# A recurrent state with exact arithmetic and a quantised feed-forward on 8 cores: pieces by signs per partition, weight parts on other engines, another order of copies, repeated products

## The chip, the cores and the metric

The kernel runs on the 8 cores of one Trainium2 chip, two dies of four. Each core has the engines TensorE (PE, with its weight loads PEld), VectorE (DVE), ScalarE (ACT), GpSimd (POOL) and SyncE (SP), which run their own queues in order and meet at semaphores. The metric is the device time of the slowest core in microseconds; lower is better.

## What is computed

Shapes: x is 128 rows of 32 steps of 128 features; cond is the first state.

```python
# recurrence over 32 steps
h_t = tanh(x_t @ Wx + b + h_{t-1} @ Wh)
# feed-forward on all states hs, with quantisation to 16 bits by the largest magnitude of the whole tensor
hs = act_qdq(hs)
up   = act_qdq(hs @ lpbq_dequant(w_up).T)      # weights to 4 bits in blocks of 32
gate = act_qdq(hs @ lpbq_dequant(w_gate).T)
gate = act_qdq(gate * fixed_qdq_u16(sigmoid(gate)))
o    = act_qdq(gate * up)
out  = x + o @ lpbq_dequant(w_down).T
```

The peaks are over all 128 rows, so every core computes the states and products of all rows for the peaks, and the output of its own 16 rows.

## The kernel before

The first block (`exact_and_plain`) does two things side by side. For its own 16 rows a core computes the first 11 steps (`EXACT`) so that each float32 sum is rounded as a fixed chain of additions would be. For this, x, h and the weights are cut into a high and a low piece. TensorE multiplies a diagonal matrix of the pieces (`x_diag`, `h_diag`; `spread` makes it from a mask, L264) with the whole weights `st_all`, after a large constant was added (`grid_bias`, L372, and L379 behind it): these are the grid products, L377. Then the low products (L386) take the weight parts `st_hh`, `st_hl` and `st_ll`, which are zero but for some groups of 32 partitions. ScalarE copies the grid (`copy_grid`, L526) and the low part (`copy_low`, L533). DVE makes prefix sums of the grid (`prefix_sums`, a scan, L789), ScalarE (for h, L546) or GpSimd (for x, L342) negates them, ScalarE makes the last bytes of x odd (`make_x_odd`, L539), and the three interleaved links are folded, h by DVE (L799), x by ScalarE row by row (`fold_x`, L557). DVE then evaluates tanh by a long row of small instructions (L823 to L902) and splits the new state (`split_state`, L781 to L783). TensorE selects quarters of it (L471), DVE spreads them into `h_diag`, and the next step goes on.

The x products of step t+1 are made in step t, in `X_ORDER`. Between them stands side work in 11 slots a step: first 32 plain steps of the recurrence for all rows (`plain`, steps 0 to 2, L407, L408, L568), then weights turned and tokens scaled (step 3), 48 tiles of the up and gate products for their peaks (steps 4 to 7, L432 on TensorE and L590 on ScalarE), then gate tiles (steps 8 to 10, L440, L598). There are two PSUM banks for the side work (`SIDE_BANKS`), so a tile waits for ScalarE's copy of the tile before the last.

The set-up of the first block on DVE, in order: the mask, constants, `select`, the pieces of x of step 0 (`input_pieces`, L756 and L760), their spread, the whole weights of x (`whole_weights`, L766 and L770), the split of the first state, the weight parts of x (`weight_parts`, L778), a second spread, the whole weights of h, then step 0 with the weight parts of h and the other pieces of x. ScalarE meanwhile writes zeros and ones (L638 to L649). The pieces are made by a copy or product to the rounding type fp32r on all partitions, followed by a subtraction on two groups of 32 partitions.

The second block (`feed_forward`) goes on with the other 21 own steps (`own_step`): two small products on TensorE (L1159, L1160), a tanh on ScalarE (L1200), one after the other. After each own step TensorE does repeated products whose result nobody reads (`keep_clock`, L1166) and one up tile (L1148); ScalarE does sigmoids and magnitudes of the gate, later copies of up tiles (L1213); DVE does the peak of gate times sigmoid and the products, L1299 to L1319. Then come the products of the core's own tokens, the second peak and the last product (L1192).

## Time and profile before

| | |
|---|---|
| median of 3 runs | 460.53 us (460.48 to 461.37) |
| profiled execution | 460.92 us |
| its span on the slowest core (core 4) | 458.9 us |
| spans of the 8 cores | 449.6 to 458.9 us |
| busy, share of the span | PE 71%, DVE 91%, ACT 83%, POOL 16% |

The profile's times are of one execution, on core 4 where no other core is named, in microseconds from the start of the span. The granted TensorE clock (PEclk) is a share of 2.4 GHz; 0.50 is 1.2 GHz. The shares of busy time are means over stages with different limits, and the stage tells which engine is waited for.

### The profile page before, as it was taken

What the parts mean: (1) busy time and instruction counts of PE and PEld (TensorE: products, weight loads), DVE (VectorE), ACT (ScalarE), POOL (GpSimd) and SP (SyncE); (2) the same over time, 40 slices, a digit from 0 to 9 for tenths busy, and PEclk for the clock granted to TensorE, in tenths of its full rate; (3) what the DMA queues carried; (4) which work ended last, traced back from release to release, by engine and by line L of the source; (5) the groups of instructions that cost most, each with busy time, mean ns of one, the idle gap of its engine ahead of it and who ended that gap; (6) DMA issues with size and microseconds to landing.
All of it is one profiled execution on the core that took longest, in us unless ns stands there. A gap on an engine that the chain in (4) does not pass through costs nothing. (4 is left out here: it accounts for less than half of the span.)

```text
span 458.9 us, 4655 instructions; the slowest of 8 cores (449.6 to 458.9 us)
## 1 busy us (share of the span) xinstructions
PE 327.1 (71%) x1490; PEld 239.9 (52%) x1490; DVE 418.9 (91%) x617; ACT 382.8 (83%) x752; POOL 73.5 (16%) x47
## 2 busy tenths in 40 slices
PE   2937867947854767956956966966875846789887
PEld 2926756846744543733733643653563622556556
DVE  8899999899999988699999899899989799895885
ACT  6688597797798498998997998998898999974871
POOL 0133140140113140140140140140110110000000
PEclk9988795987885597987996996996987986956998
DMA  8400000000000000000000000000000000000000
GB/s 208 145 1 1 0 1 0 1 1 1 1 0 0 0 2 1 0 0 1 0 1 0 1 0 1 2 1 0 0 2 1 0 1 0 1 0 1 0 0 23
DMA packets 1896, 4.59 MB, mean 10 GB/s; under 512 B 464, under 2 KB 1104, under 8 KB 1744
## 3 DMA queue, kind: packets, MB, share of 16 engines
q1 hardware_dynamic: 1872, 4.30, 3.4%
q8 instruction: 11, 0.18, 0.2%
q14 instruction: 13, 0.11, 0.1%
HBM read 4.04 MB, written 0.26 MB: 9 GB/s over the span
## 5 line engine op out<-in xcount | busy, mean ns | idle before, releaser
L557 ACT ACTIVATE x_links<-x_links 128x384 f32<-128x384 f32 x156 | 80.3, 551 | 0.0
L342 POOL TENSOR_SCALAR x_links<-x_links 128x1016 f32<-128x1016 f32 x22 | 34.9, 1588 | 281.8 <-DVE x_links L789 189.7
L799 DVE TENSOR_REDUCE h_sums<-h_links 128x8 f32<-128x3064 f32 x22 | 72.5, 3336 | 2.9 <-ACT h_links L546 2.8
L432 PE MATMUL side<-hs_all,wT 128*128 128x512 f32 x96 | 54.4, 681 | 26.2 <-ACT gate L590 26.2
L386 PE MATMUL x_prod<-x_diag,st_hh 128*128 128x256 f32 x88 | 39.6, 450 | 25.0 <-ACT x_grid_part L526 25.0
L789 DVE TENSOR_TENSOR_SCAN x_links<-keep,x_grid_part 128x1024 f32<-128x1024 f32 x22 | 50.3, 2286 | 1.6 <-ACT x_grid_part L526 1.6
L789 DVE TENSOR_TENSOR_SCAN h_links<-keep,h_grid_part 128x1024 f32<-128x1024 f32 x22 | 49.0, 2268 | 0.0
L533 ACT COPY x_links<-x_prod 128x512 f32<-128x512 f32 x44 | 37.8, 867 | 10.9 <-PE x_prod L386 9.9
L539 ACT ACTIVATE x_links<-x_links 128x512 int8<-128x512 uint8 x22 | 42.7, 1943 | 0.4
L372 PE MATMUL x_prod<-ones,bias_in 128*128 128x512 f32 x44 | 26.3, 597 | 21.7 <-DVE st_all L770 8.7
L590 ACT ACTIVATE gate<-side,scale 128x512 f32<-128x512 f32 x48 | 32.6, 697 | 9.5 <-PE side L432 9.2
L440 PE MATMUL side<-hs_all,wT 128*128 128x512 f32 x48 | 28.3, 713 | 16.8 <-ACT gate L598 16.8
L386 PEld LDWEIGHTS x_prod<-x_diag,st_hh 128*128 128x128 f32 x88 | 21.2, 241 | 36.1 <-ACT x_grid_part L526 30.8
L432 PEld LDWEIGHTS side<-hs_all,wT 128*128 128x128 f32 x96 | 18.9, 215 | 39.3 <-ACT gate L590 32.0
L264 POOL TENSOR_TENSOR x_diag<-mask,x_piece 128x2048 fp32r<-128x2048 f32 x10 | 36.4, 3645 | 7.1 <-issue 7.1
L546 ACT ACTIVATE h_links<-h_links 128x1016 f32<-128x1016 f32 x22 | 35.9, 1630 | 0.0
L557 ACT ACTIVATION_READ_ACCUMULATOR x_links<-x_links 128x1 f32 x156 | 35.6, 228 | 0.0
L264 DVE TENSOR_TENSOR h_diag<-mask,h_prod 128x1024 fp32r<-128x1024 f32 x22 | 25.8, 1213 | 10.4 <-PE h_prod L471 10.4
L533 ACT COPY h_links<-h_prod 128x512 f32<-128x512 f32 x44 | 34.6, 885 | 0.3 <-PE h_prod L386 0.3
L526 ACT ACTIVATE h_grid_part<-h_prod 128x512 f32<-128x512 f32 x44 | 25.2, 600 | 9.4 <-PE h_prod L379 9.4
L407 PE MATMUL side<-hs_all,wx 128*128 128x128 f32 x64 | 16.6, 347 | 22.2 <-ACT hs_all L568 22.2
L1148 PE MATMUL y<-hs_all,wT 128*128 128x512 f32 x48 | 30.7, 744 | 0.0
(197 smaller groups left out, 945.8 us busy)
## 6 DMA issues: line engine op xcount, KB each, us to landing
hs_all<-in_xT_all SPq DMA_DIRECT2D x1, 2048.0 KB, 12.3
gate<-in_w_ffn SPq DMA_DIRECT2D x1, 576.0 KB, 13.7
gate<-in_x_rep SPq DMA_DIRECT2D x1, 352.0 KB, 3.4
gate<-in_wx_rep SPq DMA_DIRECT2D x1, 256.0 KB, 3.6
gate<-in_wh_rep SPq DMA_DIRECT2D x1, 256.0 KB, 5.9
xT_own<-in_xT_own SPq DMA_DIRECT2D x1, 256.0 KB, 13.8
out<-o_sum SPq DMA_DIRECT2D x2, 128.0 KB, 1.7
wx<-in_wx SPq DMA_DIRECT2D x1, 64.0 KB, 3.6
```

Source lines behind the costliest of these rows:

```text
L264: return engine.tensor_tensor(diagonal(c, u)[:, :, rows, :], mask[:, :].unsqueeze(1).unsqueeze(1).broadcast_to(shape), quarters.unsqueeze( ...
L342: nc.gpsimd.tensor_scalar(minus_slots(c)[:, rows, 0:P - 1], prefix_slots(c)[:, rows, 0:P - 1], -1.0, 1.0, ALU.mult, ALU.mult).then_inc(neg ...
L386: last = nc.tensor.matmul(out[:, s], st[c][:, g, :], diagonals(c, u, g, b), start=False, stop=(st is st_ll), skip_group_check=True)
L432: nc.tensor.matmul(side[n % SIDE_BANKS][:, :], wT[:, j, m, :], token_chunk(c), start=True, stop=True).then_inc(y_ready, 1)
L533: nc.scalar.copy(bank_slots(low_slots(c), g), groups(bank)).then_inc(low_copied[c], 1)
L539: nc.scalar.activation(x_last_bytes(I8)[:, rows, late_links], x_last_bytes(U8)[:, rows, late_links], ACT.Copy, scale=-128.0).then_inc(x_ma ...
L546: nc.scalar.mul(minus_slots(c)[:, rows, 0:P - 1], prefix_slots(c)[:, rows, 0:P - 1], -1.0) \
L557: nc.scalar.activation(row, row, ACT.Copy, accum_out=xw[:, u, n:n + 1]).then_inc(x_rows_summed, 1)
L590: nc.scalar.activation(y_stage[:, i, :], side[n % SIDE_BANKS][:, :], ACT.Abs, scale=scale[:, HS:HS + 1]) \
L789: v.tensor_tensor_scan(links[c][:, rows, :].rearrange("p n (k a) -> p (n k) a", a=3)[:, :, 1], keep[:, :, :].rearrange("p n k -> p (n k)") ...
L799: return v.tensor_reduce(h_sums[:, rows], links[H][:, rows, 0:CHAIN - 1], AX.X, ALU.add)
L1148: nc.tensor.matmul(y[at % BANKS][:, :], weights, moving, start=True, stop=True).then_inc(tile_y, 1)
```

## The change

- `input_pieces` and `whole_weights` are each two instructions over all 128 partitions: a product with a sign per partition (`signs[:, c, 0]`, -1 where the low piece belongs), and a second one that multiplies the source by 0 or 1 (`signs[:, c, 1]`) and adds the first result. GpSimd writes `signs` with 16 instructions on 32 partitions; DVE waits for them ahead of the first pieces.
- `weight_parts` leaves DVE. ScalarE makes those of x (after its zeros), GpSimd those of h (first thing in its queue after the set-up, with a wait of its own until they are written). TensorE waits for one semaphore for each.
- ScalarE writes `ones` ahead of `select`. It copies the x grid banks 2 and 3 of step 0 directly after the low banks 0 and 1, ahead of `make_x_odd(0, 0)` and of its waits for `loaded` and `b_linked`; before, they came after these.
- TensorE repeats products into `h_prod[:, 0]` that nobody reads: 11 ahead of the first x product, and in the exact steps by the table `KEEP_CLOCK[t]` at three places: behind the two x grid banks, behind the first low product of x, and behind the second. Each place waits until ScalarE has copied all low banks of h of the step.
- In the feed-forward the number of repeats after own steps 0 to 8 is 4, 6, 6, 6, 13, 1, 1, 8, 1 (before: 4, 4, 4, 4, 5, 0, 0, 0 and none), the up tile of own step 7 moves to own step 8, and 30 instead of 20 repeats stand ahead of the wait for the own product.

```diff
+        KEEP_CLOCK = {t: (0, 0, 0) for t in range(EXACT)}
+        KEEP_CLOCK.update({t: (8, 0, 0) for t in range(1, PLAIN_STEPS)})
+        KEEP_CLOCK[FIRST_TILE_STEP] = (0, 15, 0)
+        KEEP_CLOCK.update({t: (9, 18, 0) for t in range(FIRST_TILE_STEP + 1, PEAK_STEP)})
+        KEEP_CLOCK[PEAK_STEP] = (14, 0, 14)
+        KEEP_CLOCK[PEAK_STEP + 1] = (4, 15, 0)
+        KEEP_CLOCK[PEAK_STEP + 2] = (24, 0, 0)
...
+            def weight_parts(c):
+                pool.wait_ge(whole_ready[c], 1)
+                pool.wait_ge(zeroed, ZEROS[c])
+                for st, s in PARTS_OF_WEIGHTS:
+                    nc.gpsimd.tensor_scalar(st[c][s], f(st_all[c][s]), -1.0, 1.0, ALU.mult, ALU.mult) \
+                        .then_inc(weights_ready[c], 1)
...
+            def keep_clock(t, place):
+                n = KEEP_CLOCK[t][place]
+                if n:
+                    pe.wait_ge(low_copied[H], G * (t + 1))
+                for _ in range(n):
+                    nc.tensor.matmul(h_prod[:, 0, :], bias_in[:, :], ones[:, :], start=True, stop=True)
...
                 if more_x:
                     for g in HALVES[0]:
                         x_grid(t + 1, g)
+                keep_clock(t, 0)
                 slot = GRID_SLOT + 1
                 side_work(t, slot)
-                for part, half in X_ORDER:
+                for n, (part, half) in enumerate(X_ORDER):
                     for g in half:
                         slot += 1
                         side_work(t, slot)
                         if more_x:
                             (x_low if part else x_grid)(t + 1, g)
+                        if n == 0 and g == half[0]:
+                            keep_clock(t, 1)
+                    if n == 0:
+                        keep_clock(t, 2)
...
-            for part in (x_grid, x_low):
-                for g in HALVES[0]:
+            act.wait_ge(whole_ready[X], 1)
+            act.wait_ge(zeroed, ZEROS[X])
+            for st, s in PARTS_OF_WEIGHTS:
+                nc.scalar.mul(st[X][s].rearrange("p g k -> p (g k)"), f(st_all[X][s]).rearrange("p g k -> p (g k)"), -1.0) \
+                    .then_inc(weights_ready[X], 1)
+            for part, half in ((x_grid, HALVES[0]), (x_low, HALVES[0]), (x_grid, HALVES[1])):
+                for g in half:
                     part(0, g)
             make_x_odd(0, 0)
...
             def input_pieces(units):
-                setup(v.tensor_copy(x_piece[:, :, units, :], x_rep[:, :, units, :]))
+                setup(v.tensor_scalar(x_piece[:, :, units, :], x_rep[:, :, units, :], signs[:, 0, 0:1], None, ALU.mult))
                 settle()
-                for q in (1, 3):
-                    s = slice(K * q, K * q + K)
-                    v.tensor_tensor(x_piece[s, :, units, :], x_rep[s, :, units, :], f(x_piece[s, :, units, :]),
-                                    ALU.subtract).then_inc(x_ready, 1)
+                v.scalar_tensor_tensor(out=x_piece[:, :, units, :], in0=x_rep[:, :, units, :], scalar=signs[:, 0, 1:2],
+                                       in1=f(x_piece[:, :, units, :]), op0=ALU.mult, op1=ALU.add).then_inc(x_ready, 1)
...
-    EARLY_UPPER_STEPS = (0, 1, 2, 3, 5, 6, 7)
+    EARLY_UPPER_STEPS = (0, 1, 2, 3, 5, 6, 8)
...
-    KEEP_CLOCK = [4 * (i < MAGNITUDE_STEPS) + 5 * (i not in EARLY_UPPER_STEPS) for i in range(BANKS + 1)]
+    KEEP_CLOCK = (4, 6, 6, 6, 13, 1, 1, 8, 1)
...
-            keep_clock(20, z_own)
+            keep_clock(30, z_own)
```

In the order fences the left column is the line in the file of that version. DVE in the set-up, from the weight parts of x to the first x scan, before:

```order
L778 TENSOR_SCALAR st_hh<-st_all 32x512
L778 TENSOR_SCALAR st_ll<-st_all 32x512
L778 TENSOR_SCALAR st_hl<-st_all 64x512
L264 TENSOR_TENSOR x_diag<-mask,x_piece 128x4x256
L766 TENSOR_SCALAR st_all<-gate 128x512
L770 SCALAR_TENSOR_TENSOR st_all<-gate,st_all 32x512 x2
L264 TENSOR_TENSOR h_diag<-mask,h_prod 128x4x256 x2
L778 TENSOR_SCALAR st_hh<-st_all 32x512
L778 TENSOR_SCALAR st_ll<-st_all 32x512
L778 TENSOR_SCALAR st_hl<-st_all 64x512
L789 SCALAR_TENSOR_TENSOR x_links<-keep,x_grid_part 128x1024 x2
```

The same place now:

```order
L269 TENSOR_TENSOR x_diag<-mask,x_piece 128x4x256
L810 TENSOR_SCALAR st_all<-gate,signs 128x512
L812 SCALAR_TENSOR_TENSOR st_all<-gate,signs,st_all 128x512
L269 TENSOR_TENSOR h_diag<-mask,h_prod 128x4x256 x2
L824 SCALAR_TENSOR_TENSOR x_links<-keep,x_grid_part 128x1024 x2
```

The six weight parts are gone, and the two subtractions on 32 partitions are one instruction on 128.

TensorE in step 5, from the end of the second x grid bank to the third pair of tiles (`side` is a tile, each of which the trace shows as two passes), before:

```order
L379 MATMUL x_prod<-ones,bias_out 128x512
L432 MATMUL side<-hs_all,wT 128x512 x2
L386 MATMUL x_prod<-x_diag,st_hh 128x256
L386 MATMUL x_prod<-x_diag,st_hl 128x256
L386 MATMUL x_prod<-x_diag,st_ll 128x256
L386 MATMUL x_prod<-x_diag,st_hh 128x256
L386 MATMUL x_prod<-x_diag,st_hl 128x256
L386 MATMUL x_prod<-x_diag,st_ll 128x256
L432 MATMUL side<-hs_all,wT 128x512 x2
```

The same place now:

```order
L408 MATMUL x_prod<-ones,bias_out 128x512
L437 MATMUL h_prod<-ones,bias_in 128x512 x9
L469 MATMUL side<-hs_all,wT 128x512 x2
L415 MATMUL x_prod<-x_diag,st_hh 128x256
L415 MATMUL x_prod<-x_diag,st_hl 128x256
L415 MATMUL x_prod<-x_diag,st_ll 128x256
L415 MATMUL x_prod<-x_diag,st_hh 128x256
L415 MATMUL x_prod<-x_diag,st_hl 128x256
L415 MATMUL x_prod<-x_diag,st_ll 128x256
L437 MATMUL h_prod<-ones,bias_in 128x512 x18
L469 MATMUL side<-hs_all,wT 128x512 x2
```

Nine repeats stand ahead of the first pair of tiles, and 18 ahead of the second.

TensorE after own step 4, with own steps 5 to 8, before:

```order
L1166 MATMUL y<-ones,bias_in 128x256 x5
L1159 MATMUL z_own<-xT_own,wx 128x16
L1160 MATMUL z_own<-hs_own,wh 128x16
L1148 MATMUL y<-hs_all,wT 128x512
L1159 MATMUL z_own<-xT_own,wx 128x16
L1160 MATMUL z_own<-hs_own,wh 128x16
L1148 MATMUL y<-hs_all,wT 128x512
L1159 MATMUL z_own<-xT_own,wx 128x16
L1160 MATMUL z_own<-hs_own,wh 128x16
L1148 MATMUL y<-hs_all,wT 128x512
L1159 MATMUL z_own<-xT_own,wx 128x16
L1160 MATMUL z_own<-hs_own,wh 128x16
```

The same place now:

```order
L1200 MATMUL y<-ones,bias_in 128x256 x13
L1193 MATMUL z_own<-xT_own,wx 128x16
L1194 MATMUL z_own<-hs_own,wh 128x16
L1200 MATMUL y<-ones,bias_in 128x256
L1182 MATMUL y<-hs_all,wT 128x512
L1193 MATMUL z_own<-xT_own,wx 128x16
L1194 MATMUL z_own<-hs_own,wh 128x16
L1200 MATMUL y<-ones,bias_in 128x256
L1182 MATMUL y<-hs_all,wT 128x512
L1193 MATMUL z_own<-xT_own,wx 128x16
L1194 MATMUL z_own<-hs_own,wh 128x16
L1200 MATMUL y<-ones,bias_in 128x256 x8
```

The repeats after own step 4 are 13 instead of 5, one more stands in own steps 5 and 6, and the tile of own step 7 has made room for 8 repeats.

## Rows read from the trace of the kernel before

**Rows 1.** Waits of DVE: engine, line, waited for, us, times, longest.
```profile
DVE h_diag L264 <- PE h_prod L471: 10.4, 6, 3.7
DVE x_links L1319 <- ACT up_abs L1213: 5.1, 1, 5.1
DVE h_sums L799 <- ACT h_links L546: 2.8, 3, 1.4
DVE z L823 <- ACT x_links L557: 2.3, 4, 1.3
```

**Rows 2.** Timeline of PE, step 5: start, us, engine, line, operation, tiles, [idle before].
```profile
197.68 1.88 PE L432 MATMUL side<-hs_all,wT 128*128 128x512 f32 x4
202.37 0.58 PE L386 MATMUL x_prod<-x_diag,st_hh 128*128 128x256 f32 x1 [2.81 <-ACT x_grid_part L526]
...
209.46 3.37 PE L432 MATMUL side<-hs_all,wT 128*128 128x512 f32 x4 [5.45 <-ACT gate L590]
```

**Rows 3.** Stretches of core 4: stretch, us, busy of each engine, PEclk.
```profile
202.10:212.30 10.20, 4.48 (x11) 2.65 (x11) 10.03 (x6) 9.30 (x30) 1.87 (x1) 0.50 0.00 0
...
403.40:420.50 17.10, 16.74 (x42) 10.38 (x41) 15.01 (x12) 8.69 (x20) 0.41 (x1) 0.50 0.00 0
...
431.60:442.20 10.60, 10.58 (x26) 4.86 (x27) 10.53 (x6) 10.60 (x19) 0.00 (x0) 1.00 0.00 0
```

**Rows 4.** Waits of ACT from 173 to 182 us, step 4.
```profile
ACT gate L590 <- PE side L432: 1.9, 2, 1.0
```

**Rows 5.** Timeline of DVE at the start of step 5.
```profile
189.81 1.22 DVE L264 TENSOR_TENSOR h_diag<-mask,h_prod 128x1024 fp32r<-128x1024 f32 x1 [3.70 <-PE h_prod L471]
```

**Rows 6.** A stretch of core 0, columns as in rows 3.
```profile
402.00:420.00 18.00, 17.24 (x78) 10.59 (x78) 17.25 (x12) 13.19 (x31) 0.41 (x1) 1.00 0.00 1
```

**Rows 7.** Timeline of ACT among the own states, core 4.
```profile
416.52 0.27 ACT L1200 ACTIVATE hs_own<-z_own,b_col 128x16 f32<-128x16 f32 x1 [1.71 <-PE z_own L1160]
...
422.48 0.27 ACT L1200 ACTIVATE hs_own<-z_own,b_col 128x16 f32<-128x16 f32 x1 [0.45 <-PE z_own L1160]
```

**Rows 8.** Timeline of DVE, set-up, step 0 and start of step 1.
```profile
7.17 1.40 DVE L770 SCALAR_TENSOR_TENSOR st_all<-gate,st_all 32x512 fp32r<-32x512 f32 x2
...
9.19 0.41 DVE L778 TENSOR_SCALAR st_hh<-st_all 32x512 fp32r<-32x512 f32 x1
...
10.53 1.22 DVE L264 TENSOR_TENSOR x_diag<-mask,x_piece 128x1024 fp32r<-128x1024 f32 x1
...
21.04 2.29 DVE L789 TENSOR_TENSOR_SCAN x_links<-keep,x_grid_part 128x1024 f32<-128x1024 f32 x1 [1.58 <-ACT x_grid_part L526]
...
23.75 1.67 DVE L760 TENSOR_TENSOR x_piece<-gate,x_piece 32x640 fp32r<-32x640 f32 x2
25.45 4.47 DVE L789 TENSOR_TENSOR_SCAN h_links<-keep,h_grid_part 128x1024 f32<-128x1024 f32 x2
...
53.63 2.33 DVE L264 TENSOR_TENSOR h_diag<-mask,h_prod 128x1024 fp32r<-128x1024 f32 x2
```

**Rows 9.** Timeline of ACT in step 0.
```profile
15.92 0.89 ACT L533 COPY x_links<-x_prod 128x512 f32<-128x512 f32 x1 [3.67 <-PE x_prod L386]
...
38.06 1.05 ACT L526 ACTIVATE x_grid_part<-x_prod 128x512 f32<-128x512 f32 x2
...
50.73 0.37 ACT L568 ACTIVATE hs_all<-side,b_col 128x128 f32<-128x128 f32 x1 [0.80 <-PE side L408]
```

**Rows 10.** Groups of POOL: shapes, count, busy, mean ns, idle before.
```profile
L342 POOL TENSOR_SCALAR x_links<-x_links 128x1016 f32<-128x1016 f32 x22 | 34.9, 1588 | 281.8 <-DVE x_links L789 189.7 <-DVE h_links L789 92.1
```

**Rows 11.** Timeline of PE, products with constant operands.
```profile
36.74 0.63 PE L372 MATMUL x_prod<-ones,bias_in 128*128 128x512 f32 x1
37.17 0.63 PE L377 MATMUL x_prod<-x_diag,st_all 128*128 128x256 f32 x2
...
441.62 2.95 PE L1166 MATMUL z_own<-ones,bias_in 128*128 128x256 f32 x20
```

**Rows 12.** Waits of ACT from 403 to 422 us, own states.
```profile
ACT hs_own L1200 <- PE z_own L1160: 9.1, 7, 1.7
```

More of the change, by code:

```diff
@@ L158, in exact_and_plain @@
         unit = sb("unit", [P, 2])
+        signs = sb("signs", [P, 2, 2])
         w_deq = sb("w_deq", [P, 9, P])
@@ L207, in exact_and_plain @@
         setup_done = sem("setup_done")
-        whole_ready, weights_ready = [sem("wx_whole_ready"), sem("wh_whole_ready")], sem("weights_ready")
+        whole_ready = [sem("wx_whole_ready"), sem("wh_whole_ready")]
+        weights_ready = [sem("wx_parts_ready"), sem("wh_parts_ready")]
         x_ready = sem("x_ready")
@@ L234, in exact_and_plain @@
         units_set, ones_set, keep_ready = sem("units_set"), sem("ones_set"), sem("keep_ready")
+        signs_set = sem("signs_set")
         ZEROS = (4, 7)
+        LOW_QUARTERS = ((1, 3), (1, 2))
+        PARTS_OF_WEIGHTS = ((st_hh, slice(0, K)), (st_ll, slice(K, 2 * K)), (st_hl, slice(2 * K, P)))
         block = ctx.enter_context(nc.Block())
@@ L330, in _ @@
                 nc.gpsimd.memset(f(bias[0:1, :]), value).then_inc(biases_ready, 1)
+            for c in range(2):
+                for q in range(G):
+                    low = q in LOW_QUARTERS[c]
+                    for i, value in enumerate((-1.0 if low else 1.0, float(low))):
+                        nc.gpsimd.memset(signs[K * q:K * q + K, c, i:i + 1], -value if c else value) \
+                            .then_inc(signs_set, 1)
+            def weight_parts(c):
[4 more added lines that the diff above has]
+                        .then_inc(weights_ready[c], 1)
             def x_diagonal(u):
@@ L348, in share @@
                                                bass.bass_isa.ReduceOp.absmax).then_inc(peak_shared, 1)
+            weight_parts(H)
+            pool.wait_ge(weights_ready[H], len(PARTS_OF_WEIGHTS))
             for t in range(EXACT):
@@ L460, in _ @@
             pe.wait_ge(biases_ready, 2)
+            for _ in range(11):
+                nc.tensor.matmul(h_prod[:, 0, :], bias_in[:, :], ones[:, :], start=True, stop=True)
             pe.wait_ge(x_first_diag, 1)
-            pe.wait_ge(whole_ready[X], 2)
+            pe.wait_ge(whole_ready[X], 1)
             for g in HALVES[0]:
@@ L477, in _ @@
                 if t == 0:
-                    pe.wait_ge(weights_ready, 3)
+                    pe.wait_ge(weights_ready[X], 3)
                     for g in HALVES[0]:
@@ L483, in _ @@
                         x_grid(0, g)
-                    pe.wait_ge(whole_ready[H], 2)
+                    pe.wait_ge(whole_ready[H], 1)
                 if t:
@@ L496, in _ @@
                     side_work(t, 0)
-                    pe.wait_ge(weights_ready, 6)
+                    pe.wait_ge(weights_ready[H], 3)
                 side_work(t, GRID_SLOT)
@@ L637, in _ @@
             act.wait_ge(units_set, 2)
+            nc.scalar.copy(ones[:, :], unit[:, 1:2].broadcast_to([P, 512])).then_inc(ones_set, 1)
             nc.scalar.copy(select[:, :, :, :].rearrange("p e g k -> p (e g k)"),
                            unit[:, 0:1].broadcast_to([P, 2 * G * P])).then_inc(zeroed, 1)
-            nc.scalar.copy(ones[:, :], unit[:, 1:2].broadcast_to([P, 512])).then_inc(ones_set, 1)
             for c in (X, H):
@@ L657, in _ @@
                 more_x = t + 1 < EXACT
-                if t == 0:
-                    for g in HALVES[1]:
-                        x_grid(0, g)
-                else:
+                if t:
                     side_work(t, 0)
@@ L754, in input_pieces @@
             def input_pieces(units):
[L756 removed]
+                setup(v.tensor_scalar(x_piece[:, :, units, :], x_rep[:, :, units, :], signs[:, 0, 0:1], None, ALU.mult))
                 settle()
[L758 to L761 removed]
+                v.scalar_tensor_tensor(out=x_piece[:, :, units, :], in0=x_rep[:, :, units, :], scalar=signs[:, 0, 1:2],
+                                       in1=f(x_piece[:, :, units, :]), op0=ALU.mult, op1=ALU.add).then_inc(x_ready, 1)
             def whole_weights(c):
                 dve.wait_ge(w_loaded[c], 16)
[L766 removed]
+                setup(v.tensor_scalar(st_all[c][:, :, :], w_rep[c][:, :, :], signs[:, 1, 0:1], None, ALU.mult))
                 settle()
[L768 to L778 removed]
+                v.scalar_tensor_tensor(out=st_all[c][:, :, :], in0=w_rep[c][:, :, :], scalar=signs[:, 1, 1:2],
+                                       in1=f(st_all[c][:, :, :]), op0=ALU.mult, op1=ALU.add).then_inc(whole_ready[c], 1)
             def split_state(h):
@@ L1007, in _ @@
             dve.wait_ge(x_loaded, 16)
+            dve.wait_ge(signs_set, 4 * G)
             input_pieces(slice(0, 1))
-            dve.wait_ge(x_ready, 2)
+            dve.wait_ge(x_ready, 1)
             spread(v, X, 0, f(x_piece[:, :, 0, first_rows]), first_rows).then_inc(x_first_diag, 1)
```

14 lines of the change are left out of this document (1 added, 13 removed).

## The prediction

> **What bounds the kernel now.** I read the views in this order: the cores, the waits of VectorE (DVE), the timelines of the set-up and of two step ends, and the granted TensorE clock by stretches.
>
> The profiled execution is 460.9 us for a span of 458.9 us, against a median of 460.53; the sum below is made against the span of core 4 and then carried to the median. The cores do not agree: core 0 does the same program in 449.6 us. The time is that of the slowest core.
>
> In the eleven exact steps DVE is the chain. It waits seldom: 10.4 us in six waits of the spread of the state over the diagonal (h_diag) for TensorE's select products, 2.8 us for ScalarE's negated h links and 2.3 us for ScalarE's folds of x; a wait of 5.1 us lies in the feed-forward [rows 1]. Each microsecond of DVE work ahead of the first step, and each of these waits, is a microsecond of the end, until ScalarE or TensorE becomes the later one.
>
> The waits for the select products come from the step before. ScalarE folds x for some 6 us there, and TensorE stands idle: in step 5 for 2.81 us and then for 5.45 us before the tiles at 209.46, whose four passes take 3.37 us where those at 197.68 took 1.88 [rows 2]. Its granted clock is 0.50 (1.2 GHz) from 202.1 to 212.3 [rows 3]. ScalarE waits for such slow tiles, in step 4 twice and 1.9 us in all [rows 4], finishes the step late, and TensorE reaches the next select late: 3.70 us of DVE wait at 189.81 [rows 5].
>
> In the feed-forward the own states run through TensorE and ScalarE by turns. Core 4 has the clock at 0.50 from 403.4 to 420.5, core 0 has it at 1.00 from 402 to 420 [rows 3, 6]. At the low level ScalarE waits 1.71 us for an own state, at the full one 0.45 [rows 7]. This is what core 0 is ahead by.
>
> **The set-up, on DVE.** (a) The weight parts leave DVE: three instructions that begin at 9.19, with the next work at 10.53, so 1.34 us, and the same three once more for the h weights. That is 2.68 us [rows 8]. (b) Two operations on 32 partitions become one on 128. A duration goes by the elements of a partition, so each pair costs half: 1.40 becomes 0.70 for the weights, twice, and 1.67 becomes 0.84 for the ten later units of x: 2.2 us [rows 8]. The pair for unit 0 has 64 elements and is not counted. (c) The wait of 1.58 us at 21.04 goes: ScalarE now copies x banks 2 and 3 before it makes the bytes odd, and no longer after it [rows 8]. Together DVE reaches the h scans of step 0 (25.45) 6.5 us earlier.
>
> Two prices are not in the trace. The product with a sign per partition replaces a conversion: at the least it costs nothing more; at the most it goes at the rate of the two-input operation, 0.70 us for 512 elements, that is 0.4 us more for 640. I take 0.1 us, since it reads one tensor like the conversion; the bound stays in the range. The sixteen sign writes on GpSimd lie under DVE's own first 4.8 us; from nothing to 16 times the 0.2 us of a small instruction, 3.2 us, starting at 1.7, they end at 4.9. So 0 to 0.1 us.
>
> **The parts on the other engines.** ScalarE has room: it is idle for 3.67 us before its first low copy of x [rows 9]. It copies 512 elements in 0.53 us (two in 1.05 us at 38.06), so three products are 1.6 us, and the low products of x can start once they are done, near 9.5 instead of behind DVE's spread. GpSimd takes 1.59 us for 1016 elements [rows 10], so 0.8 us each and 2.4 us for three; whole h weights stand near 10.6, the parts at 13, and the first low product of h is at 22 or later. Nobody waits for them.
>
> **What the set-up is worth at the end of step 0.** ScalarE's chain moves less than DVE's. Its first low copy (15.92, after a wait of 3.67) comes some 4.3 us earlier, but then three copies, two negations and eight folds follow, and it stands at 38.06 only 3.6 us earlier. From there to its last plain state (50.73) it needs 12.7 us [rows 9]. TensorE is then free at about 47.1, while DVE has the state at 45.0. The select ends and h_diag begins at 48.5 instead of 53.6 [rows 8]: **5.1 us** gained, 5.0 with the 0.1 us above, 1.4 us of the 6.5 turned into a new wait before h_diag in step 1. The eleven repeats ahead of all this start when the ones are written, now ScalarE's first copy and so near 2.7 us, and take 0.43 us each at 1.2 GHz (the product at 36.74 and the next one's start at 37.17) [rows 11], so they end by 7.5, before the whole x weights at 7.7. They cost nothing and leave a warm clock.
>
> **The repeats in the exact steps.** At 2.4 GHz one costs half of 0.43, 0.22 us. The nine and the 18 of step 5 are 2.0 and 3.9 us, in gaps of 2.81 and 5.45 us [rows 2]; the 15 of step 4 are 3.2 us in a gap like the second. They fit with 0.8 to 1.9 us left, nothing waits behind them, and ScalarE's 1.9 us a step [rows 4] go. Of the 10.4 us of waits for the select I count: step 5 loses 1.9 of its 3.7; the other five, 6.7 us together, are 1.3 us in the mean and vanish. That is 10.4 - 1.8 = **8.6 us**. Of the 2.8 us for the negated links 0.8 us goes (step 9, where ScalarE starts the step earlier); the rest lies in step 4, whose first half stays slow because step 3 gets no repeats. The 2.3 us for the folds stay. After step 10 ScalarE's late gate tiles are a little faster: 0.3 us. Sum here **9.7 us**, from 0 (the clock falls all the same) to 14 (all waits of the group go).
>
> **The feed-forward.** ScalarE's waits for own states from 403 to 422 are 9.1 us in seven [rows 12]. At the full clock the first two vanish, because ScalarE has sigmoids to do there, and the five others become 0.45: 9.1 - 2.3 = 6.8 us less. The 13 repeats after own step 4 cost 0.14 to 0.15 us each (2.95 us for twenty) [rows 11], 1.9 us in a gap of that length. The one or eight in steps 5 to 8 lengthen these by 0.1 to 0.2 us, 0.4 us together. So **6.4 us**. DVE's wait of 5.1 us [rows 1] shrinks with it, and its own chain then ends 0.3 us after the states, which I leave inside the rounding. Ten more repeats ahead of the own product lie in an idle stretch: nothing.
>
> **Sum.** 5.0 + 9.7 + 6.4 = 21.1 us: span 437.8, and 460.5 - 21.1 = **439.4 us**. A check from the other side: core 0 has no tail loss. Its gain is 5.0 and about 8 of the waits, 449.6 - 13 = 436.6 us. The slowest core is then no longer far from the fastest.
>
> **Rivals.**
> 1. *The repeats carry part of the way.* After 18 repeats 1.5 us idle remain, after 8 in steps 1 and 2 some 4 us. If the clock still falls in half of the places, half of 9.7 and half of 6.4 are lost: 447.5 us. For it: the cores differ now although they run the same instructions, so the fall hangs on small things. Against it: the longest idle time that is left is short beside the gaps of today.
> 2. *More goes than I count.* The waits for negated links and folds go too, 4.3 us more: 435.1 us. For it: a core with a warm clock copies the h banks earlier. Against: step 3 is left as it is.
> 3. *A chip that gives less clock to busy cores.* All eight cores now feed TensorE nearly without a break. If that lowers the full level to 13/16, dense stretches take 1.23 times as long: own steps 16 times 0.3, the 24 passes of the gate products 2.4, the step ends 2.2, together 9.4 us: 448.8 us. Against it stands the stretch 431.6 to 442.2, with TensorE busy 10.58 of 10.60 us, on every core in its own time near this one, and a clock of 1.00 [rows 3]. The Trainium skill's page "TensorE: Matmul & The Clock Gate", Part 1, says that a die with three or more cores in dense matmuls is held at 13/16 of the clock. By that rule this change would lose about 9 us of its gain; the row speaks against it for as long as 10.6 us.
> 4. *Slower: the repeats themselves run at the low level.* The queue of TensorE is in order, so the tiles stand behind them. At 0.43 us, 27 repeats hold it for 11.6 us where 8.3 are idle: 3.3 us in each of steps 5 to 7, 1.3 in step 4, 3.0 in step 8, 1.8 in step 9, so 16 us; and 25 or so repeats more among the own states at 0.21 us, 5.3 us. Against the 5.0 us of the set-up that is 16 us more: 477 us. It decides from about 7 us of lateness on. Against it: the slow stretch of step 5 begins at 202.1 [rows 3], 2.5 us after TensorE's last work at 199.6 [rows 2], and the first nine repeats would start before that, at full clock.
> 5. *The clock does nothing, only the set-up counts:* 455.5 us.
>
> **The numbers.** The forecast has 0.55, the rivals in their order 0.20, 0.12, 0.06, 0.04 and 0.03. The predicted time is the forecast's, 439.4. The range reaches to rivals 1 and 2 with the bounds of the unknown prices, 434 to 448 us, which leaves out 0.13. A difference of 0.2% (0.9 us) is about what a measurement of this kernel can tell from none. Faster: all cases but the fourth, less a small rest for a cancellation, 0.95; within 0.2%: 0.01; slower 0.04.
>
> **What will show it.** The scan of h in step 0 begins near 19 us instead of 25.45, and no 1.58 us wait stands before the second scan of x; h_diag of step 1 waits by 1 to 1.5 us. The gate tile waits of ScalarE shrink from 1.9 to some 0.3 us in steps 4 to 9, with the slow stretches there gone or cut. The clock is 1.00 through all own states on every core, and own states follow each other in 1.3 us on all of them. The spans of the cores lie within 4 us instead of 9.3. The prediction is wrong if the tiles stand behind repeats (TensorE busy, ScalarE waiting), if the granted clock shows a third level, or if DVE waits before h_diag stay above 5 us in sum.

## The result, and the profile after

The changed kernel takes 445.7 us (median of 4 runs, 444.5 to 459.6) against 460.8 us on the same chip: a ratio of 0.9666, 95% interval 0.9618 to 0.9714. A second set of runs (after_again, below) gave 0.9654 (0.9632 to 0.9676). The forecast was 439.4 in a range of 434 to 448. So the time lies in the range, 5 us above the value (by the profiled execution; 6 by the median). Now and then the cores of one die or pair are disturbed in an execution, as in the one of 459.6 us; ratios leave such runs out, and traces are read on another core.

The profiled execution took 444.5 us. The cores of the kernel after, span and mean granted clock:

```profile
core 5: 442.7 us, clock 0.893
core 6: 439.6 us, clock 0.915
core 7: 440.5 us, clock 0.919
```

The slowest and the fastest core are 3.1 us apart, where they were 9.3. The waits of DVE on core 5, for comparison with [rows 1]:

```profile
engine line waited for: us in total, times, longest us
DVE h_diag L269 <- PE h_prod L510: 4.6, 3, 1.8
...
DVE h_sums L834 <- ACT h_links L590: 2.6, 3, 1.2
DVE z L858 <- ACT x_links L601: 2.1, 3, 1.3
```

h_diag waits 4.6 us where it waited 10.4; the waits for negated links (2.6 us for 2.8) and folds (2.1 for 2.3) are nearly as before. The timeline of DVE, core 5, to be laid beside [rows 5, 8] (start, duration, and in brackets the idle time before it):

```profile
10.09 0.75 DVE L812 SCALAR_TENSOR_TENSOR st_all<-gate,signs,st_all 128x512 fp32r<-128x512 f32 x1
...
17.92 0.85 DVE L802 TENSOR_SCALAR x_piece<-gate,signs 128x640 fp32r<-128x640 f32 x1
18.80 2.04 DVE L804 SCALAR_TENSOR_TENSOR x_piece<-gate,signs,x_piece 128x640 fp32r<-128x640 f32 x1
20.77 2.28 DVE L824 TENSOR_TENSOR_SCAN h_links<-keep,h_grid_part 128x1024 f32<-128x1024 f32 x1
...
48.92 2.32 DVE L269 TENSOR_TENSOR h_diag<-mask,h_prod 128x1024 fp32r<-128x1024 f32 x2
...
82.10 1.22 DVE L269 TENSOR_TENSOR h_diag<-mask,h_prod 128x1024 fp32r<-128x1024 f32 x1 [1.75 <-PE h_prod L510]
...
183.24 2.35 DVE L269 TENSOR_TENSOR h_diag<-mask,h_prod 128x1024 fp32r<-128x1024 f32 x2 [1.84 <-PE h_prod L510]
```

The second x scan has no wait ahead of it. The h scan of step 0 begins at 20.77, 4.7 us earlier and not 6.5; h_diag of step 1 at 48.92 instead of 53.63, again 4.7. A step later DVE waits 1.75 us for select (82.10), so not all of this is kept. On cores 0 to 4 and 6 the wait comes in step 1 already, 0.5 to 2.1 us long. In the step of [rows 5] the wait went from 3.70 to 1.84, as forecast. GpSimd beside the pieces, core 5:

```profile
12.70 0.61 POOL L356 TENSOR_SCALAR st_hh<-st_all 32x512 fp32r<-32x512 f32 x1 [9.68 <-issue]
13.39 2.47 POOL L356 TENSOR_SCALAR st_ll<-st_all 32x512 fp32r<-32x512 f32 x1
15.94 2.48 POOL L356 TENSOR_SCALAR st_hl<-st_all 64x512 fp32r<-64x512 f32 x1
18.50 1.69 POOL L369 TENSOR_SCALAR x_links<-x_links 128x1016 f32<-128x1016 f32 x1
```

The same weight part takes 0.61 us while DVE still spreads h, and 2.47 beside a DVE scan (DVE scans x from 13.02 to 18.00), and DVE's second piece takes 2.04 us beside GpSimd's negation. Below, its free price is 0.88. The two engines hold each other up. The Trainium skill's page "SBUF — State Buffer", section "SBUF: two separate sides", says that DVE and GpSimd shut each other out of a shared port pair for a whole instruction, when DVE's is in a two-port mode, or has two SBUF inputs and GpSimd's reads SBUF; these rows agree: the part of 2.47 us ends at 15.86, its own 0.6 us behind the end of the first scan near 15.3.

ScalarE's waits on core 5: first those for tiles at the same place of step 4 as [rows 4], which is now 168.3 to 177.3 us, then those for the nine own states (the sixth to the fourteenth) of [rows 12], now 392 to 403 us:

```profile
ACT gate L634 <- PE side L469: 0.3, 2, 0.2
```

```profile
ACT hs_own L1234 <- PE z_own L1194: 2.1, 5, 0.5
```

1.9 became 0.3 us, and 9.1 in seven became 2.1 in five: the first two vanish and the five others are 0.45 at most, as forecast. TensorE in the step of [rows 2], the nine and the 18 repeats of step 5:

```profile
193.85 3.92 PE L437 MATMUL h_prod<-ones,bias_in 128*128 128x512 f32 x9 [2.54 <-ACT h_links L577]
...
200.02 4.26 PE L437 MATMUL h_prod<-ones,bias_in 128*128 128x512 f32 x18
```

The 18 take 0.23 us each, at the full clock. The nine come behind 2.54 us of idle time and take 0.42 each, with a granted clock of 0.52 from 194.0 to 197.4. The end of the kernel, TensorE by windows (length, busy, granted clock), core 5 and core 6:

```profile
core 5: us, PE busy (x), PEclk, DMA share, GB/s
202.10:212.30 10.20, 9.23 (x35) 1.00 0.00 0
403.40:416.70 13.30, 11.49 (x49) 1.00 0.00 1
416.70:442.20 25.50, 21.84 (x98) 0.82 0.03 10
...
core 6: us, PE busy (x), PEclk, DMA share, GB/s
...
416.70:442.20 25.50, 17.75 (x95) 1.00 0.03 10
```

The slow windows of [rows 3] are gone: 1.00 from 202 to 212 and from 403 to 416.7. A new level, 0.81, begins in the gate products at 416.7 to 417.8 and lasts to the end, on cores 0 to 5 and not on 6 and 7.

Core 7 loses time at the end in another way. TensorE's first products behind the own states, core 7, then core 6:

```profile
411.55 4.54 PE L1182 MATMUL y<-hs_own,wT 128*128 128x512 f32 x6 [1.80 <-DVE hs_own L1375]
...
412.37 2.84 PE L1182 MATMUL y<-hs_own,wT 128*128 128x512 f32 x6 [1.79 <-DVE hs_own L1375]
```

Both wait 1.8 us for DVE, in a gap that the change leaves without repeats. On core 7 the clock is then 0.50 from 412.5 to 415.9, and six passes take 1.7 us longer. From its last own state to the end core 6 needs 28.7 us, core 7 30.4 and core 5, at 0.81, 30.7.

| stretch (core 4 before, core 5 after) | before | after | gain | forecast |
|---|---|---|---|---|
| to h_diag of step 1 | 53.6 | 48.9 | 4.7 | 5.0 |
| from there to the first own state | 338.7 | 332.2 | 6.5 | 9.7 |
| first to last own state | 38.3 | 30.9 | 7.4 | 6.4 |
| last own state to the end | 28.3 | 30.7 | -2.4 | 0 |

The sum is 16.2 us, forecast 21.1. It compares two cores in two executions: the own states took 31.0 us on core 0 before and 38.3 on core 4, so 7.4 is the gain of the slowest core and not of every core.

### The profile page after: what moved, and what is told of

The parts are those of the page before. It is cut to its first block and busy times, and to the rows that moved or that the text cites. A ratio compares the mean times of both kernels' runs of the same rounds, so it can differ in the third digit from the quotient of the medians.

```text
span 442.7 us, 5127 instructions; the slowest of 8 cores (439.6 to 442.7 us)
## 1 busy us (share of the span) xinstructions
PE 357.4 (81%) x1719; PEld 268.2 (61%) x1719; DVE 415.9 (94%) x607; ACT 384.1 (87%) x755; POOL 80.1 (18%) x66
## 5 line engine op out<-in xcount | busy, mean ns | idle before, releaser
L601 ACT ACTIVATE x_links<-x_links 128x384 f32<-128x384 f32 x156 | 80.3, 549 | 0.0
L437 PE MATMUL h_prod<-ones,bias_in 128*128 128x512 f32 x183 | 53.2, 448 | 19.3 <-ACT h_links L577 19.3
L437 PEld LDWEIGHTS h_prod<-ones,bias_in 128*128 128x128 f32 x183 | 39.4, 222 | 30.2 <-ACT h_links L577 21.7
L469 PE MATMUL side<-hs_all,wT 128*128 128x512 f32 x96 | 46.9, 597 | 5.6 <-ACT gate L634 5.6
L824 DVE TENSOR_TENSOR_SCAN h_links<-keep,h_grid_part 128x1024 f32<-128x1024 f32 x22 | 48.9, 2266 | 0.0
L415 PE MATMUL x_prod<-x_diag,st_hh 128*128 128x256 f32 x88 | 36.3, 412 | 9.8 <-ACT x_grid_part L570 9.8
L401 PE MATMUL x_prod<-ones,bias_in 128*128 128x512 f32 x44 | 24.5, 556 | 8.9 <-POOL x_diag L269 6.1
L406 PEld LDWEIGHTS h_prod<-h_diag,st_all 128*128 128x128 f32 x88 | 19.5, 235 | 15.1 <-DVE h_diag L269 12.6
L415 PEld LDWEIGHTS x_prod<-x_diag,st_hh 128*128 128x128 f32 x88 | 18.4, 210 | 16.8 <-ACT x_grid_part L570 11.9
```

What stands on the lines that cost most here:

```text
L415: last = nc.tensor.matmul(out[:, s], st[c][:, g, :], diagonals(c, u, g, b), start=False, stop=(st is st_ll), skip_group_check=True)
L437: nc.tensor.matmul(h_prod[:, 0, :], bias_in[:, :], ones[:, :], start=True, stop=True)
L469: nc.tensor.matmul(side[n % SIDE_BANKS][:, :], wT[:, j, m, :], token_chunk(c), start=True, stop=True).then_inc(y_ready, 1)
L601: nc.scalar.activation(row, row, ACT.Copy, accum_out=xw[:, u, n:n + 1]).then_inc(x_rows_summed, 1)
L824: v.tensor_tensor_scan(links[c][:, rows, :].rearrange("p n (k a) -> p (n k) a", a=3)[:, :, 1], keep[:, :, :].rearrange("p n k -> p (n k)") ...
```

## The experiments

Ratios are to the kernel before, measured on the same chip; 0.001 is 0.46 us. Where a chip was another one, only ratios are compared.

**1. Parts put together.** Four kernels on one chip. Each leaves lines of the change away:

```diff
 # setup_only: neither table, nor the eleven
-            for _ in range(11):
-                nc.tensor.matmul(h_prod[:, 0, :], bias_in[:, :], ones[:, :], start=True, stop=True)
-        KEEP_CLOCK.update({t: (8, 0, 0) for t in range(1, PLAIN_STEPS)})
...
-    KEEP_CLOCK = (4, 6, 6, 6, 13, 1, 1, 8, 1)
-            keep_clock(30, z_own)
+            keep_clock(20, z_own)
 # setup_exact_repeats: only the feed-forward as before
 # setup_own_repeats: only the exact steps' repeats and the eleven left away
```

> The changed kernel without any added repeat: none ahead of the first x product, none in the exact steps, the feed-forward as before. Theory (the terms add, and the 13/16 clock comes from all cores meeting in the dense gate products at once): the set-up alone gives about 5 us, so 455.5 us; own states stay slow on three or more cores, the cores are 8 to 9 us apart at the end, and no core shows a granted clock of 0.81. Rival (the set-up only pays with a warm clock ahead of it): under 3 us gained, 458 us or more, because the select of step 0 runs at the low level and h_diag waits.

> The changed kernel with the feed-forward of before: set-up and repeats in the exact steps, but not those among the own states. Theory: own states are slow on some cores as before, so the cores arrive at the gate products apart and no core falls to 0.81; the exact steps end 9.5 us earlier than before and the time is near 449 to 450 us. Rival (the repeats of the exact steps are the load that brings the 0.81): a stretch at 0.81 appears on most cores near 417 us here too.

> The changed kernel without the eleven early repeats and without those of the exact steps: set-up and the repeats among the own states. Theory: all cores keep the clock in the own states (7 us), meet in the gate products and fall to 0.81 there (2 us lost), so 455.5 - 7.4 + 2.4, near 450.5 us, and the cores end within 4 us. Rival (the repeats of the exact steps bring the 0.81): no 0.81 here, about 448 us.

> The changed kernel once more, for a comparison on the same chip. 444.5 to 447 us; the stretch at 0.81 on most cores again. If the terms add, its gain is that of the exact repeats (about 6 us) and of the own repeats (about 5 us) on top of the set-up's 5.

| kernel | ratio | interval |
|---|---|---|
| setup_only | 0.9942 | 0.9921 to 0.9963 |
| setup_own_repeats | 0.9895 | 0.9865 to 0.9924 |
| setup_exact_repeats | 0.9743 | 0.9680 to 0.9806 |
| after_again (the change) | 0.9654 | 0.9632 to 0.9676 |

By the middle values the set-up alone gives 2.7 us, the repeats of the exact steps with the eleven 9.2 on top of it, the feed-forward's 2.2 on top of the set-up and 4.1 on top of the rest (that interval is wide: the four runs are 443.7 to 450.2 us). For setup_only the rival holds, under 3 us gained. For setup_own_repeats both forecasts missed: 450.5 and 448 us were expected, 455.9 came. The set-up alone is worth half of the forecast; in its trace the waits grow behind it. DVE, core 5 of setup_only, the sum of a wait and the timeline of step 0:

```profile
DVE h_diag L269 <- PE h_prod L502: 15.1, 8, 3.8
```

```profile
12.53 2.35 DVE L269 TENSOR_TENSOR h_diag<-mask,h_prod 128x1024 fp32r<-128x1024 f32 x2 [1.69 <-PE h_prod L502]
14.79 2.29 DVE L816 TENSOR_TENSOR_SCAN x_links<-keep,x_grid_part 128x1024 f32<-128x1024 f32 x1
18.90 2.29 DVE L816 TENSOR_TENSOR_SCAN x_links<-keep,x_grid_part 128x1024 f32<-128x1024 f32 x1 [1.82 <-ACT x_grid_part L562]
21.10 0.53 DVE L794 TENSOR_SCALAR x_piece<-gate,signs 128x640 fp32r<-128x640 f32 x1
21.67 0.89 DVE L796 SCALAR_TENSOR_TENSOR x_piece<-gate,signs,x_piece 128x640 fp32r<-128x640 f32 x1
```

TensorE is at the low level in step 0, and both the select and the x grid products come late. So the wait of [rows 8] stays even with the copies in the new order. The last two rows are the free price of the pieces: 1.42 us, where the kernel before pays 2.14.

In setup_exact_repeats the own states took 32.0 to 32.7 us with the feed-forward as before. In the kernel before they took 31.0 us on core 0 and 38.3 on core 4. The old feed-forward loses 0 to 7 us by where the slow stretch falls; the new table gives 30.9 to 31.4 on all cores of setup_own_repeats and of both executions of the change. But it gives back a part at the end. On seven cores of setup_own_repeats and on core 7 of after_again the clock falls to 0.50 behind the last own state, as on core 7 above, and the time from there to the end is 30.4 us instead of 28.3 to 28.9. In before, setup_only and setup_exact_repeats, with the old table, it does not fall there on any of the 24 cores. From the first own state to the end setup_exact_repeats takes 60.3 to 60.9 us, the change 59.7 to 61.8: in these executions the new table removes the scatter more than it gains.

The level of 0.81 appeared in none of the four, after_again, the same kernel, included, for which it was expected. So the repeats do not bring it by themselves, and the theory that they do missed for setup_own_repeats too. Its last own state to the end took 28.9 us, core 4, against 30.7 above.

**2. The eleven early repeats.**

```diff
-            for _ in range(11):
-                nc.tensor.matmul(h_prod[:, 0, :], bias_in[:, :], ones[:, :], start=True, stop=True)
```

> The changed kernel without the 11 repeats ahead of the first x product; all else as changed. The prediction held that the eleven cost nothing and leave a warm clock. Theory A (the warm clock matters in step 0): select of step 0 runs on a cold clock (four products 2.3 us instead of 1.1 us apart from the split), the h_diag of steps 0 and 1 come 1 to 2 us later, the state of step 1 about 1 to 1.5 us later, and the time is 445.5 to 446.5 us against 444.5 of the change. Theory B (ScalarE's chain of copies and rows sets the end of step 0, whatever TensorE's clock): state of step 0 within 0.3 us of the change, time 444.0 to 445.0.

Ratio 0.9731 (0.9660 to 0.9802). DVE of core 3 in step 0:

```profile
12.51 2.35 DVE L269 TENSOR_TENSOR h_diag<-mask,h_prod 128x1024 fp32r<-128x1024 f32 x2 [1.68 <-PE h_prod L508]
14.78 2.48 DVE L822 TENSOR_TENSOR_SCAN x_links<-keep,x_grid_part 128x1024 f32<-128x1024 f32 x1
19.11 2.29 DVE L822 TENSOR_TENSOR_SCAN x_links<-keep,x_grid_part 128x1024 f32<-128x1024 f32 x1 [1.84 <-ACT x_grid_part L568]
```

The two waits of setup_only are back, with every other repeat in place. The states of steps 0 and 1 are 2.1 and 1.7 us later than on core 3 of the change (48.7 and 81.7 against 46.6 and 80.0). Theory A holds in the trace. The time by the ratio, 448.4 us, lies above its range of 445.5 to 446.5, and the interval alone does not prove it.

**3. The weight parts.** Both calls of `weight_parts` back on DVE, at their old places, and out of ScalarE and GpSimd.

```diff
+            weight_parts(X)
             spread(v, X, 0, f(x_piece[:, :, 0, late_rows]), late_rows).then_inc(x_first_diag, 1)
...
                 if t == 0:
+                    weight_parts(H)
                     dve.wait_ge(keep_ready, 1)
```

> The changed kernel with weight_parts of both x and h back on DVE (three tensor_scalar each, at their old places), all repeats and the two-instruction pieces kept. DVE has about 2.7 us more in the set-up: 1.3 us ahead of the second x spread and 1.4 us in step 0. Theory A (DVE's row of set-up work sets the end of step 0): state of step 0 2 to 2.7 us later than the change, a part of it taken back by the h_diag waits of steps 1 and 2, time 446 to 447.2. Theory B (the waits behind TensorE and ScalarE absorb it): state of step 1 within 0.7 us, time 444.3 to 445.3.

Ratio 0.9649 (0.9561 to 0.9737), no slower than the change: theory B for the time, on two runs of 443.7 and 443.8 us. The state of step 0 comes at 48.8 instead of 46.8. The state of step 1 is at 80.1 on every core, and in the change at 78.2 to 80.3. Much of what DVE wins by losing the parts it spends waiting for select in step 1 or 2. Why, the timeline of TensorE shows, core 5 of the change, ahead of the wait of 1.75 us at 82.10:

```profile
79.72 0.39 PE L445 MATMUL side<-hs_all,wh 128*128 128x128 f32 x2
80.56 0.49 PE L444 MATMUL side<-hs_all,wx 128*128 128x128 f32 x2 [0.46 <-ACT hs_all L612]
80.89 0.39 PE L445 MATMUL side<-hs_all,wh 128*128 128x128 f32 x2
81.03 1.04 PE L510 MATMUL h_prod<-h_split,select 128*128 128x16 f32 x8
```

The state was there at 78.15, but two plain products that wait for ScalarE's copy stand ahead of select in TensorE's queue. The side work of steps 0 to 2 sets the pace there, not DVE. (The table behind experiment 6 has a hint that one or two us of the parts are kept.)

**4. The copy order.**

```diff
-            for part, half in ((x_grid, HALVES[0]), (x_low, HALVES[0]), (x_grid, HALVES[1])):
+            for part, half in ((x_grid, HALVES[0]), (x_low, HALVES[0])):
...
-                if t:
+                if t == 0:
+                    for g in HALVES[1]:
+                        x_grid(0, g)
+                else:
```

> The changed kernel with ScalarE's copies of x grid banks 2 and 3 of step 0 back behind make_x_odd and its waits. Theory A: DVE's second x scan waits for these copies again (1.6 us in the trace before), the state of step 0 comes 1 to 2 us later, time 445.5 to 446.5. Theory B (make_x_odd and the h copies come earlier by as much, so it evens out): state of step 0 within 0.3 us, time 444 to 445.

Ratio 0.9634 (0.9574 to 0.9694): no loss. DVE of its core 4, then GpSimd:

```profile
16.57 3.68 DVE L827 TENSOR_TENSOR_SCAN x_links<-keep,x_grid_part 128x1024 f32<-128x1024 f32 x1 [1.24 <-ACT x_grid_part L570]
20.17 0.52 DVE L805 TENSOR_SCALAR x_piece<-gate,signs 128x640 fp32r<-128x640 f32 x1
20.73 0.88 DVE L807 SCALAR_TENSOR_TENSOR x_piece<-gate,signs,x_piece 128x640 fp32r<-128x640 f32 x1
21.53 2.29 DVE L827 TENSOR_TENSOR_SCAN h_links<-keep,h_grid_part 128x1024 f32<-128x1024 f32 x1
```

The wait is back, 1.24 us, and the pieces take 1.40 us instead of the change's 2.89. The order only moves where DVE and GpSimd meet: there the scan paid (3.68 us for 2.29), here the pieces.

> The changed kernel with the weight parts of x and h back on DVE and ScalarE's copies of x grid banks 2 and 3 of step 0 back in the old order; pieces in two instructions and all repeats kept. Theory A (neither move is worth anything once the clock is kept: each alone gave 443.7 and 442.5): 442 to 444.5, ratio 0.961 to 0.966. Theory B (they cover for one another: with both undone DVE waits in step 0 for ScalarE's copies, 1.8 us, and nothing absorbs it): 446 to 448, ratio 0.970 to 0.975.

With both undone the ratio is 0.9682 (0.9646 to 0.9717), 0.0016 to 0.0028 above the change's two values, within the intervals. Neither theory's range holds it alone; the two moves together are worth 0 to 2 us.

**5. All repeats, no set-up edit.** The kernel before with both tables, the eleven, the 30 at the own product, and `ones` written first.

> The kernel before with every repeated product of the change (11 ahead of the first x product with ones written first, the exact steps' table, the feed-forward's table, 30 at the own product) and the up tile moved, but none of the other set-up edits: pieces in three and four instructions, weight parts on DVE, copies in the old order. Theory A (the set-up edits are worth something of their own): the weight parts and the copy order showed nothing, the pieces take 3.8 us less of DVE, of which the h_diag wait of step 1 or 2 takes up to 2.9; so the time is 445.5 to 449, ratio 0.968 to 0.975. Theory B (the h_diag wait in steps 1 and 2 absorbs the whole set-up): ratio within 0.003 of the change's (0.9654 to 0.9666), 444 to 445.5.

Ratio 0.9722 (0.9700 to 0.9743), theory A: the set-up is worth 2.6 to 3.1 us under the repeats, by time as much as alone (another chip, so by ratios). The state of step 1 is at 82.5 to 82.8. With the pieces in two instructions and all else old (parts_and_order_old) it is at 80.1: most of the set-up's gain is the pieces, whole weights included.

**6. The places of the exact steps.**

```diff
 # no_plain_repeats
-        KEEP_CLOCK.update({t: (8, 0, 0) for t in range(1, PLAIN_STEPS)})
 # more_repeats: a fourth place, behind the last x grid bank
-        KEEP_CLOCK.update({t: (8, 0, 0) for t in range(1, PLAIN_STEPS)})
+        KEEP_CLOCK.update({t: (12, 0, 0) for t in range(1, PLAIN_STEPS)})
+        KEEP_CLOCK[TOKENS_STEP] = (8, 0, 8, 20)
 # double_tile_repeats
-        KEEP_CLOCK.update({t: (9, 18, 0) for t in range(FIRST_TILE_STEP + 1, PEAK_STEP)})
+        KEEP_CLOCK.update({t: (18, 36, 0) for t in range(FIRST_TILE_STEP + 1, PEAK_STEP)})
```

> The changed kernel without the 8 repeats in each of steps 1, 2 and 3 (the steps that carry the plain recurrence); those of steps 4 to 10, the 11 early and the feed-forward's kept. Theory A (those repeats themselves ran at the low level in step 2 and shorten nothing): waits for h_diag within 0.5 us of the change (4.3 to 4.6), time 444 to 445. Theory B (they keep part of the select products fast): waits 2 to 4 us longer in steps 1 to 4, state of step 4 1.5 us or more later, time 446 to 448.

> The changed kernel with 12 instead of 8 repeats in steps 1 and 2, and in step 3 with 8 behind the x grid banks, 8 behind the second low product and 20 behind the last x grid bank. Theory A (the granted clock falls where TensorE idles between the side work and the select products; more repeats keep it up): the waits for h_diag in steps 1 to 3 (3 us and 1.8 us) and of step 4 (1.2 + 1.3 us) shrink by 2 to 4 us in sum, time 441 to 443. Theory B (repeats stand ahead of the plain products of the next slots and the clock falls all the same): no shorter waits, time 444 to 447.

> The changed kernel with 18 and 36 instead of 9 and 18 repeats in steps 5 to 7 (27 more of 0.22 us, about 5.8 us of TensorE a step). Theory A (TensorE has room: it idles for more than that per step, and tiles wait for ScalarE anyway): steps 5 to 7 stay at 34.2 us, h_diag comes without a wait, time 443.5 to 445. Theory B (tiles stand behind the repeats, ScalarE's copies come later and DVE waits for z or h_diag): steps 5 to 7 grow by 1 us or more each, time 447 to 452.

Without those of steps 1 to 3: 0.9641 (0.9619 to 0.9663), nothing lost, theory A for the time (the waits for h_diag differ by core, 3.5 to 7.1 us against 3.4 to 5.0). With more of them: 0.9680 (0.9607 to 0.9752), nothing gained, theory B (7.7 us of h_diag waits on core 3). Repeats in the plain steps are worth nothing that can be told, so the exact steps' gain is that of steps 4 to 10 and of the eleven.

Doubled in steps 5 to 7: 1.0039 (1.0017 to 1.0061), slower than the kernel before and than theory B. Core 5, TensorE around one step end and DVE behind it:

```profile
194.07 7.27 PE L437 MATMUL h_prod<-ones,bias_in 128*128 128x512 f32 x18 [2.55 <-ACT h_links L577]
...
203.60 8.34 PE L437 MATMUL h_prod<-ones,bias_in 128*128 128x512 f32 x36
...
223.80 1.35 PE L510 MATMUL h_prod<-h_split,select 128*128 128x16 f32 x8
```

```profile
225.19 1.22 DVE L269 TENSOR_TENSOR h_diag<-mask,h_prod 128x1024 fp32r<-128x1024 f32 x1 [7.41 <-PE h_prod L510]
```

The first 18 come behind 2.55 us of idle time and take 0.40 us each, mostly the low level; the 36 take 0.23. Meanwhile ScalarE waits 8.19 us for one tile. The state was ready at 215.6, select begins at 223.8. h_diag's waits are 24.3 us, 19.7 more than in the change, for 81 more repeats. At 0.23 us these are 18.6 us, 6.2 a step. The three waits are 7.4, 4.5 and 6.1 us on core 5, and 4.5 to 6.1 on every other core (15.3 in sum on core 0). So most of an added repeat's length lies on the path, and the table of the change leaves at most some 1.7 us a step of room in steps 5 to 7, in some steps none.

What each kernel has reached at its first own state, one profiled execution each (start of the first tanh of the own steps on ScalarE; without cores 4 and 5 of no_eleven and 6 and 7 of parts_on_dve, which are at 0.81 from 377 to 379 on):

| kernel | first own state, median of the cores (range) | from it to the end |
|---|---|---|
| before | 391.2 (389.9 to 393.7) | 59.7 to 66.6 |
| setup_only | 390.9 (387.8 to 394.0) | 59.7 to 62.6 |
| setup_own_repeats | 390.2 (387.2 to 393.0) | 59.7 to 61.4 |
| repeats_only | 384.0 (382.2 to 385.3) | 59.7 to 61.7 |
| no_eleven | 382.6 (379.1 to 384.0) | 59.7 to 61.4 |
| parts_and_order_old | 381.8 (380.2 to 383.4) | 59.7 to 61.6 |
| parts_on_dve | 381.5 (380.0 to 382.7) | 59.7 to 59.9 |
| the change | 380.2 (379.1 to 381.1) | 59.7 to 61.8 |
| after_again | 379.8 (378.9 to 381.8) | 59.7 to 61.4 |
| setup_exact_repeats | 378.8 (377.5 to 381.0) | 60.3 to 60.9 |

The last three have the same code up to there and differ by 1.4 us, so differences of that size or less tell nothing. The repeats of the exact steps with the eleven are worth 10 to 12 us here. The set-up is worth 0.3 to 1.0 us without them and 4 to 5 with them: in its trace the 2.7 us of setup_only lie in the own states, whose slow stretch fell elsewhere. The eleven are worth 2.4 to 3.8. The weight parts are worth 1.3 to 2.7, at the edge of what can be told, and the ratios show nothing of it.

## Why the forecast was in range and 5 us too low

The forecast gain of 21.1 us was some 5 us too large, and the range held the time by its width, not by the sizes of its terms. By the experiments' times the terms are 2.6 to 3.1 us for the set-up (5.0 forecast), 9.2 for the exact steps with the eleven (9.7) and 2.2 to 4.1 for the feed-forward (6.4). The table of stretches divides the same gain otherwise, since it follows the slowest core of each execution.

- **Set-up, 5.0 forecast, 4.7 in place, about 3 in the time.** The size in place was near, but three steps were wrong. GpSimd's parts were given no price; they and its negation of x meet DVE's scans and pieces (2.04 and 0.85 us for 0.88 and 0.52), 1.5 us of the 1.8 by which the h scan missed 19. The eleven repeats, said to cost nothing and leave a warm clock, carry part of the set-up: without them both waits of step 0 stand. And DVE's gain was carried on to the end after one deduction of 1.4 us in step 1; this wait came on six cores (0.5 to 2.1 us) and in step 2 on core 5 (1.75). The weight parts' 2.7 us, two fifths of DVE's 6.5, are worth nothing that the times can tell from zero: TensorE's side work sets the pace in steps 0 to 2.
- **Exact steps, 9.7 forecast, 6.5 on this path.** The mis-sized term is "the other five vanish": 4.6 us of waits are left and not 1.8. Step 5 has its 1.84 as forecast, step 2 keeps 1.75 because plain products stand ahead of select, step 10 keeps 1.0. Of the 0.8 us for negated links 0.2 went. The mechanism was right for the tile steps. But the nine repeats were to start before the clock falls; on core 5 they start behind 2.54 us of idle time and take 3.9 us, not 2.0. The tiles behind them and behind the 18 run at the full clock all the same. The room left was said to be 0.8 to 1.9 us (by the forecast's own figures 2.2 in step 4); double_tile_repeats shows 0 to 1.7 a step. Rival 4's mechanism, the queue behind slow repeats, decides from at most 1.7 us above the present table, not from 7 us of lateness.
- **Feed-forward, 6.4 forecast, 7.4 on this path.** ScalarE's waits went as forecast, 9.1 to 2.1 us. The extra repeats lengthened the own steps by nothing in sum, where 0.4 was charged: the ninth gap between own states is 1.12 us instead of 0.99, and the tenth 1.31 instead of 1.43 (core 5; core 0 before). That 7.4 is near 6.4 owes something to luck, since the gain of core 4 is not the table's alone: setup_exact_repeats without it had 32.0 to 32.7 us.
- **The end, 0 forecast, 2.4 us lost.** Two things were overlooked. One is the gap of 1.8 us behind the last own state, where the clock fell on some cores (1.7 us). The other is rival 3's third level, which exists, but not where and when it was put: in the change's trace neither the own states nor the step ends show it, and it began only in the gate products. The forecast had named a third level as a sign of being wrong, and on this point it was. By the row of 10.6 us at 1.00 I took the stretch for safe; it did not speak for other executions. The comparison of cores within one execution of repeats_only gives the price, TensorE by windows:

```profile
core 0: us, PE busy (x), PEclk, DMA share, GB/s
414.70:420.70 6.00, 4.52 (x11) 1.00 0.01 3
420.70:446.00 25.30, 20.46 (x95) 0.81 0.03 10
```

```profile
core 2: us, PE busy (x), PEclk, DMA share, GB/s
413.20:420.70 7.50, 6.03 (x14) 1.00 0.01 2
420.70:441.90 21.20, 16.05 (x91) 1.00 0.04 12
```

  From the last own state to the end core 0 takes 30.7 us and core 2 28.7: 2.0 us. What brings it on stays open. The closeness of the cores is argued, not shown: after_again, with cores as close, did not have it. The chip is a rival that no run separates: on the chip of experiment 1 none of four profiled executions had the level, on that of repeats_only, parts_and_order_old, no_plain_repeats and double_tile_repeats all four.

## What to carry to other kernels

A filler that keeps TensorE's clock up must be sized against the queue behind it: up to the gap it gains, and beyond it each product costs nearly its own length on the path. Look for the gap that has no filler yet, as the 1.8 us behind the last own state. Work taken from the bounding engine is worth little where a queue of side work sets the pace a step later; undo each part alone before it is credited. Where the cores of one execution differ by more than the change is worth, read a term on all of them and not on the slowest alone. Before work goes to GpSimd, look at which instructions of DVE it will run beside.

## What the hardware showed beyond that

- Granted clock 0.8125 (1.95 GHz), from the middle of the gate products to the end, in six of twelve profiled executions, on pairs of cores: 0 to 5; 0, 1, 6 and 7 twice; 0 and 1 twice; 6 and 7. Not in the one execution of the kernel before. In two more, of no_eleven (453.9 us) and parts_on_dve (451.7), a pair had it from 377 to 379 on. The Trainium skill's page "TensorE: Matmul & The Clock Gate", Part 1, says that a whole die is held at this level; here cores 4 and 5 had it while 6 and 7 of the same die stood at 1.00, and the measurement decides.
- GpSimd beside DVE: 32x512 in 0.61 us beside DVE's spread of h and 2.47 beside a scan, 128x1016 in 1.57 alone and up to 3.49; DVE's 128x640 product in 0.52 alone and up to 1.82.
- Repeats behind 2.3 to 2.6 us of idle time ran in part at the low level on many cores (nine at 0.42 us each, 18 at 0.40), so a filler that waits for a semaphore can miss its purpose.
